# A routed mixture of experts: one list of units per engine in place of a common order, with a shorter mean, prefix count and list loads

## The chip, the core and the metric

The kernel runs on one core of a Trainium2 chip. Five engines work beside each other, each with an instruction stream of its own: TensorE (PE, its weight loads PEld), VectorE (DVE), ScalarE (ACT), GpSimd (POOL) and SyncE (SP). They wait for each other on semaphores. SBUF holds the operands, PSUM (eight banks here) the results of TensorE. The metric is the device time of one execution in microseconds (us).

## The reference, cut to what matters

x has 128 samples of 32 tokens of 128 numbers, so 4096 tokens; there are 8 experts, and each token goes to two of them.

```python
h = (x - mu) * rsqrt(var + 1e-05) * ln_g + ln_b              # over the 128 numbers of a token
h_norm = (h - h.mean(1)) * rsqrt(h.var(1) + 1e-08)           # over the 32 tokens of a sample
...                                                          # gamma, beta: a small network of the sample's subject
h = h_norm * gamma[:, None, :] + beta[:, None, :]
probs = softmax(h_flat @ router_w)
gates, idx = top_k(probs, 2); gates = gates / gates.sum(-1)
combine = zeros((N, E)).at[arange(N)[:, None], idx].add(gates)
hid = relu(einsum('nd,edf->nef', h_flat, exp_w1) + exp_b1)   # 128 -> 512
eout = einsum('nef,efd->ned', hid, exp_w2) + exp_b2          # 512 -> 128
return x + einsum('ned,ne->nd', eout, combine)
```

## The kernel before, in words

**Front.** The tokens are taken in 8 groups of 4 x 128. A group passes seven stages. STATS: mean and variance of each token (DVE L493). NORM: z = (x - mean) x rstd, two quarters on DVE (L509) and two on ACT (L383). In CENTRE the mean over a sample, made on PE by a matmul with a constant matrix `sample` (L670), is subtracted on DVE (L513); PE turns z into pZ (L679) and ACT squares it (L387). SPREAD sums the squares of each sample (DVE L516). MIX makes hT with the sample's gamma and beta (DVE L529, L530), the logits on PE (L689) and hT turned back (L694), which ACT copies twice into H (L398). CHOOSE finds the two best experts on DVE, and PE counts with six matmuls, among them those of L707, how many earlier rows chose the same expert. PLACE makes from that the row of a table in DRAM to which each token goes (`place`, L552). After groups 1, 3, 5 and 7 LIST makes a list (L570 to L599): which row and which expert each of the next tiles has.

**Tiles.** The table is cut into 71 tiles of 128 rows of one expert: 9, 25, 41 and 71 are known after the four lists. POOL sends the rows by 64 indirect DMAs (L328, eight a group). SP loads each tile back (L262). PE turns it (L716), ACT copies it to xT (L416), DVE copies the expert's weights to `w1_tile` (L609). PE makes the first product in four parts (L727), ACT adds the bias and cuts at zero (relu, L425), PE makes the second product (L741), and DVE takes it from PSUM with its bias to y (L620). POOL returns y by an indirect DMA to the token's own row (L335). There are 24 buffers of y (`Y_RING`).

**Order.** One list, `ORDER`, holds all (group, stage) units, and every engine goes through it. The first 36 units run alone (`ALONE`). Each of the other 26 is followed on each engine by one step of the tiles, in which the engine does its part of tile i, i - 1 and i - 2 (`tile_step`). As long as front units are left, tiles have four banks of PSUM (`SHARED` = 26 tiles), so tile i waits until tile i - 1 has left them. After that two halves of PSUM change about. POOL makes 32 sends, then one return and two sends in turn until all 64 are out, then returns alone. At every list SP waits until it is in SBUF, then for the sends of its groups, then it loads the tiles. Each engine that needs a tile's expert reads it into a register by one load of its own (`value_load`), one for every tile.

**End.** SP waits for all returns, loads both results of every group back (16 loads), ACT and DVE scale and add them (L449, L637, L640), and SP writes out.

Of the kernel before, what the change touches and what calls it, by code (L numbers as in the profile page):

```python
# [7 lines left out]
P = 128  # L8
# [23 lines left out]
STATS, NORM, CENTRE, SPREAD, MIX, CHOOSE, PLACE, LIST = range(8)  # L32
GATE_A, GATE_B = 8, 9
BEGINS = (0, 3, 6, 9, 13, 17, 21, 25)
ORDER = sorted((BEGINS[g] + s, g, s) for g in range(GROUPS) for s in range(LIST + 1 if g in LISTED else LIST))
ORDER = [(g, s) for _, g, s in ORDER] + [(0, GATE_A), (0, GATE_B)]

ALONE = 36

SHARED = len(ORDER) - ALONE  # L40
Y_RING, IN_RING = 24, 16
SENDS_AHEAD, SENDS_A_RETURN = 32, 2
# [6 lines left out]
def begins_phase(i):  # L49
    return i == 0 or i in TILES_BY  # L50


def conditional_moe_kernel(nc, x, ids, ln_g, ln_b, subj_emb, hyp_w1, hyp_b1, hyp_w2, hyp_b2,
# [5 lines left out]
    with ctx:  # L59
# [20 lines left out]
        sample = sb("sample", [P, P])  # L80
# [9 lines left out]
        zero_col = sb("zero_col", [P, 1])  # L90
# [30 lines left out]
        z = sb("z", [P, 2, GT, D])  # L121
        sq = sb("sq", [P, 2, GN])
# [9 lines left out]
        M = sb("M", [P, 2, GT, E])  # L132
        base = sb("base", [P, GROUPS + 1, E])
# [35 lines left out]
        pM = ps[:, 2, 0:D]  # L169
        pL, pP = ps[:, 3, 0:GT * E], ps[:, 3, 32:32 + (GT + 1) * E]  # L170
        pSeT, pHyp1, pHyp2, pSty1 = ps[0:SE, 4, 0:B], ps[0:SH, 5, 0:B], ps[0:SH, 6, 0:B], ps[0:S2, 7, 0:B]
        pGam, pBet = ps[:, 4, B:2 * B], ps[:, 5, B:2 * B]
        pB1 = ps[:, 7, 0:E * FC]
# [4 lines left out]
        def pX(i):  # L178
            return ps[:, 2 if second_half(i) else 6, 0:P]

        def pY(i):
            return ps[:, 3 if second_half(i) else 7, 0:D]

        def pHid(i, c):
            return ps[:, (0 if second_half(i) else 4) + c // 2, c % 2 * P:(c % 2 + 1) * P]

        def used_before(i):
# [3 lines left out]
        ids_in, emb_in, style_in, norm_in, router_in = (sem(n) for n in ("ids_in", "emb_in", "style_in", "norm_in", "router_in"))  # L191
        w1_in, w2_in, b1_in, b2_in = sem("w1_in"), sem("w2_in"), sem("b1_in"), sem("b2_in")
        ident_ready, sample_ready, lower_ready, tables_ready, ids_ready, filling_ready = (
            sem(n) for n in ("ident_ready", "sample_ready", "lower_ready", "tables_ready", "ids_ready", "filling_ready"))
# [4 lines left out]
        var_ready, sd_ready, rstd_ready, z_dve, z_act, mean_ps, zc_ready, zT_ps, sq_ready, vt_ready, sdt_ready = (  # L199
            sem(n) for n in ("var_ready", "sd_ready", "rstd_ready", "z_dve", "z_act", "mean_ps", "zc_ready", "zT_ps", "sq_ready", "vt_ready", "sdt_ready"))  # L200
# [25 lines left out]
        def _(sp):  # L226
# [4 lines left out]
            sp.dma_start(b_hyp1[:, :], column(hyp_b1)).then_inc(style_in, 16)  # L231
            sp.dma_start(b_hyp2[:, :], column(hyp_b2)).then_inc(style_in, 16)
            load_x(1)
            sp.dma_start(b_sty1[:, :], column(sty_b1)).then_inc(style_in, 16)
            sp.dma_start(b_gamma[:, :], column(sty_b2[0:D])).then_inc(style_in, 16)
            sp.dma_start(b_beta[:, :], column(sty_b2[D:2 * D])).then_inc(style_in, 16)
            sp.dma_start(gD[:, :], column(ln_g)).then_inc(norm_in, 16)
            sp.dma_start(bD[:, :], column(ln_b)).then_inc(norm_in, 16)
            load_x(2)
# [16 lines left out]

            def load(i):
                k = i % IN_RING
                r = sp.value_load(row_of[0:1, i:i + 1], min_val=0, max_val=TABLE_ROWS - P)
                if i >= IN_RING:  # L260
                    sp.wait_ge(loaded[k], 16 * (i // IN_RING))
                sp.dma_start(tile_in[:, i, :], rows[bass.ds(r, P), :]).then_inc(loaded[k], 16)  # L262

            for p in range(PHASES):
                new = slice(TILES_BY[p - 1] if p else 0, TILES_BY[p])
                sp.wait_ge(list_ready, p + 1)
                sp.dma_start(tile_of[:, new, :], tile_i[new, p, :]).then_inc(tiles_ready, 16)
                sp.wait_ge(tiles_ready, 16 * (p + 1))
# [19 lines left out]
        def _(pool):  # L288
            steps = [0]

            def settle(ins):
# [5 lines left out]
            pool.memset(sample[:, :], GB / N * GROUPS)  # L297
# [4 lines left out]

            settle(pool.affine_select(out=sample[:, :], in_=sample[:, :], compare_op=ALU.is_ge, fill=0.0,
                                      base=0, pattern=[[-GH, GB], [0, GH]], channel_multiplier=1))
            pool.affine_select(out=sample[:, :], in_=sample[:, :], compare_op=ALU.is_ge, fill=0.0,
                               base=GH - 1, pattern=[[GH, GB], [0, GH]], channel_multiplier=-1).then_inc(sample_ready, 1)
            pool.memset(lower[:, :], 1.0)
            pool.iota(eight_i[:, :], [[1, E]], base=0, channel_multiplier=0)
            pool.iota(first_i[:, :], [[REGION, E]], base=0, channel_multiplier=0)
            settle(pool.iota(at_i[:, :], [[0, 1]], base=0, channel_multiplier=P))  # L310
            pool.tensor_copy(eight[:, :], eight_i[:, :])
            pool.tensor_copy(base[:, 0, :], first_i[:, :])
# [27 lines left out]
            todo = TOPK * GROUPS * GT  # L340
            for s in range(SENDS_AHEAD):
                send(s)
            for i in range(NT):
                give_back(i)
                at_send = SENDS_AHEAD + SENDS_A_RETURN * i
                for s in range(min(at_send, todo), min(at_send + SENDS_A_RETURN, todo)):
                    send(s)

        @block.scalar
        def _(act):  # L350
            act.dma_start(idsB[:, :], ids.rearrange("(a b) -> a b", a=1).to_broadcast([NSUB, B])).then_inc(ids_in, 16)
            act.dma_start(emb[:, :], subj_emb).then_inc(emb_in, 16)
            act.dma_start(w_hyp1[:, :], hyp_w1).then_inc(style_in, 16)
            act.dma_start(w_hyp2[:, :], hyp_w2).then_inc(style_in, 16)
            act.dma_start(w_sty1[:, :], sty_w1).then_inc(style_in, 16)
            act.dma_start(w_sty2[:, :], sty_w2).then_inc(style_in, 16)

            act.wait_ge(hyp1_ps, 1)
            act.activation(hyp1T[:, :], pHyp1, ACT.Relu, bias=b_hyp1[:, :]).then_inc(hyp1_sb, 1)
            act.wait_ge(hyp2_ps, 1)  # L360
            act.activation(hyp2T[:, :], pHyp2, ACT.Identity, bias=b_hyp2[:, :]).then_inc(hyp2_sb, 1)
            act.wait_ge(sty1_ps, 1)
            act.activation(sty1T[:, :], pSty1, ACT.Relu, bias=b_sty1[:, :]).then_inc(sty1_sb, 1)

            def softplus():
# [7 lines left out]
            def front(g, s):  # L373
                n = g % 2
                if s == STATS:
                    if g == 0:
                        act.wait_ge(ones_ready, 1)
                    act.wait_ge(var_ready, g + 1)
                    act.activation(sd[:, g, :], mv[:, g, :, 1], ACT.Sqrt, bias=eps_ln[:, :]).then_inc(sd_ready, 1)
                elif s == NORM:  # L380
                    act.wait_ge(rstd_ready, g + 1)
                    for i in range(GT // 2, GT):
                        last = act.activation(z[:, n, i, :], X[:, g, i, :], ACT.Identity, scale=rstd[:, g, i:i + 1], bias=mrstd[:, g, i:i + 1])  # L383
                    last.then_inc(z_act, 1)
                elif s == CENTRE:
                    act.wait_ge(zT_ps, g + 1)
                    act.activation(sq[:, n, :], pZ, ACT.Square).then_inc(sq_ready, 1)  # L387
                elif s == SPREAD:
                    act.wait_ge(vt_ready, g + 1)
                    act.activation(sdt[:, n, :], vt[:, n, :], ACT.Sqrt).then_inc(sdt_ready, 1)  # L390
                    if g == 0:
                        softplus()
                elif s == MIX:
                    act.wait_ge(back_ps, g + 1)
                    if g == 0:
                        act.wait_ge(ids_ready, 1)
                    for k in range(TOPK):
                        act.activation(H[:, k, g, :, 0:D], pH.rearrange("p (i d) -> p i d", d=D), ACT.Copy).then_inc(rows_ready, 1)  # L398
                elif s == GATE_A:
                    act.wait_ge(gate_d, 1)  # L400
                    act.activation(ga[:, 1, :, :], ga[:, 0, :, :], ACT.Exp)
                    act.activation(gs[:, 1, :], gs[:, 0, :], ACT.Exp).then_inc(gate_e, 1)

            biases = {}

            def bias_at(i):
                if begins_phase(i):
# [378 lines left out]
```

## Time and profile before

| | before |
|---|---|
| median of 3 runs | 372.13 us (372.08 to 374.02) |
| the profiled execution | 371.48 us |
| its span | 369.7 us |
| busy share of the span | PE 62%, ACT 39%, DVE 38%, POOL 37% |

The span runs from the first to the last instruction that the profiler saw; the execution's time holds a little more on either side. Busy shares are means over stretches that have different limits, so no one of them names what bounds the kernel: the stretches have to be read one by one, which the rows further down are for.

### The profile page before, as it was taken

To read this page: it belongs to the slowest core of one execution; us is meant where nothing else is said; L and a number is where in the kernel's file an instruction comes from. 1 tells how busy PE (TensorE), PEld (TensorE's weight loads), DVE (VectorE), ACT (ScalarE), POOL (GpSimd) and SP (SyncE) were. 2 spreads that over 40 slices of the span, in tenths; PEclk is the share of its full clock that TensorE was granted. 3 is DMA by queue.
4 is the path that set the end of the run, shared out by engine and by line. 5 is a ranking of instruction groups with operands and counts; after the bars stand their busy time and mean duration, and the time that the engine had idled before them with its cause. 6 is when DMAs were issued, how large, how long until landed. Compare 5 with 4: busy or idle time off the path is not lost.

```text
span 369.7 us, 6551 instructions
## 1 busy us (share of the span) xinstructions
PE 230.4 (62%) x1508; PEld 216.8 (59%) x1508; DVE 139.7 (38%) x584; ACT 145.3 (39%) x458; POOL 136.6 (37%) x158
## 2 busy tenths in 40 slices
PE   2517363684685777457774279225999999999300
PEld 1416252573575766356663279125999999999200
DVE  2253646457321243143331322213334334433087
ACT  2352211020433234222342124203777777777164
POOL 4000735357036311730017302772455555555300
PEclk9999999999997587957888566755999999999855
DMA  5990101211122000112101000112233310010197
GB/s 150 342 308 15 50 21 45 72 52 51 44 73 64 29 9 8 50 50 59 39 8 50 29 2 14 51 57 59 73 95 98 94 47 29 24 35 34 56 353 279
DMA packets 25283, 27.88 MB, mean 75 GB/s; under 512 B 5586, under 2 KB 16916, under 8 KB 25247
## 3 DMA queue, kind: packets, MB, share of 16 engines
q1 hardware_dynamic: 20383, 18.82, 16.8%
q0 software_dynamic: 4320, 8.43, 6.9%
q8 instruction: 14, 0.23, 0.3%
q10 hardware_dynamic: 544, 0.22, 0.2%
q14 instruction: 22, 0.18, 0.2%
HBM read 15.94 MB, written 11.97 MB: 76 GB/s over the span
## 4 chain that ended last, share of the span: by engine, by line
PE 51%; issue 14%; DVE 12%; another core or an unknown queue 10%; ACT 6%; DMA 3%; SPq 1%; DVEq 1%; ACTq 0%; POOL 0%; POOLq 0%
PE ps L727 18%; PE ps L741 17%; PE ps L670 4%; PE ps L707 3%; PE ps L689 2%; PE ps L716 2%; DVE X L637 2%; ACT z L383 2%; PE ps L694 1%; PE ps L679 1%; DMA W<-results 1%; DVE y L620 1%; ACT H L398 1%; DVE X L640 1%
## 5 line engine op out<-in xcount | busy, mean ns | idle before, releaser
L328 POOL DMA_INDIRECT rows<-H,place x64 | 62.4, 975 | 132.1 <-DVE place L552 114.8
L425 ACT ACTIVATE hid<-ps,B 128x128 f32<-128x128 f32 x284 | 83.1, 366 | 50.5 <-remote 25.9
L741 PE MATMUL ps<-W,hid 128*128 x568 | 87.0, 303 | 20.6 <-DVE y L620 18.9
L335 POOL DMA_INDIRECT results<-y,tile_in x71 | 70.3, 991 | 77.8 <-DVE y L620 69.9
L727 PE MATMUL ps<-xT,w_tile 128*128 128x128 f32 x568 | 88.0, 304 | 17.3 <-ACT hid L425 17.3
L741 PEld LDWEIGHTS ps<-W,hid 128*128 128x128 f32 x568 | 80.2, 218 | 22.4 <-issue 22.4
L727 PEld LDWEIGHTS ps<-xT,w_tile 128*128 128x128 f32 x568 | 81.1, 219 | 18.9 <-issue 16.7
L620 DVE TENSOR_TENSOR y<-ps,B 128x128 f32<-128x128 f32 x71 | 20.7, 292 | 136.9 <-PE ps L741 76.5
L609 DVE COPY w_tile<-W 128x512 f32 x71 | 31.2, 440 | 34.5 <-PE ps L727 25.1
L689 PE MATMUL ps<-w_router,hT 128*128 128x8 f32 x64 | 14.0, 347 | 40.9 <-DVE hT L530 29.3
L689 PEld LDWEIGHTS ps<-w_router,hT 128*128 128x128 f32 x64 | 13.5, 311 | 43.5 <-issue 43.5
L416 ACT ACTIVATE xT<-ps 128x128 f32<-128x128 f32 x71 | 19.6, 276 | 40.9 <-PE ps L716 33.2
L398 ACT ACTIVATE H<-ps 128x512 f32<-128x512 f32 x16 | 8.7, 594 | 41.8 <-PE ps L694 27.5
L670 PE MATMUL ps<-z,sample 128*128 128x128 f32 x64 | 15.5, 418 | 13.4 <-ACT z L383 13.4
L670 PEld LDWEIGHTS ps<-z,sample 128*128 128x128 f32 x64 | 13.5, 311 | 15.5 <-issue 15.5
L716 PE MATMUL ps<-ident,tile_in 128*128 128x128 f32 x71 | 21.7, 305 | 0.0
L387 ACT ACTIVATE sq<-ps 128x512 f32<-128x512 f32 x8 | 4.8, 597 | 35.3 <-PE ps L679 30.1
L449 ACT ACTIVATE W<-W,gate 128x128 f32<-128x128 f32 x32 | 10.2, 390 | 10.7 <-DMA W<-results 10.5
L707 PE MATMUL ps<-M,ones 128*128 128x32 f32 (+3 forms) x64 | 13.0, 348 | 0.0
L707 PEld LDWEIGHTS ps<-M,ones 128*128 128x128 f32 x64 | 12.7, 293 | 0.0
L716 PEld LDWEIGHTS ps<-ident,tile_in 128*128 128x128 f32 x71 | 11.9, 168 | 0.1
L637 DVE SCALAR_TENSOR_TENSOR X<-W,gate,X 128x128 f32<-128x128 f32 x32 | 9.1, 344 | 7.2 <-DMA W<-results 7.2
(128 smaller groups left out, 166.9 us busy)
## 6 DMA issues: line engine op xcount, KB each, us to landing
tile_in<-rows SPq DMA_DIRECT2D x71, 64.5 KB
W<-results SPq DMA_DIRECT2D x16, 256.0 KB, 5.5
X<-in_x_dram SPq DMA_DIRECT2D x8, 256.0 KB, 4.5
W<-in_L_cond_exp_w_dram SPq DMA_DIRECT2D x1, 2048.0 KB, 11.4
out_dram<-X SPq DMA_DIRECT2D x8, 256.0 KB, 4.3
results<-y,tile_in POOLq DMA_INDIRECT x71
rows<-H,place POOLq DMA_INDIRECT x64
rows<-filling SPq DMA_DIRECT2D x8, 64.5 KB
```

Of the source, the lines that this page charges most:

```text
L328: pool.indirect_dma_start(out=rows[:, :], out_offset=bass.IndirectOffsetOnAxis(ap=place[:, g, k, i:i + 1], axis=0), in_=H[:, k, g, i, :], ...
L335: pool.indirect_dma_start(out=results[:, :], out_offset=bass.IndirectOffsetOnAxis(ap=tile_in[:, i, D:D + 1].bitcast(i32), axis=0), in_=y[: ...
L416: act.activation(xT[:, i % 2, :], pX(i), ACT.Copy).then_inc(x_sb, 1)
L425: last = act.activation(hid[:, j % 2, c, :], pHid(j, c), ACT.Relu, bias=B1[:, bass.ds(b + c, 1)])
L609: V.tensor_copy(w1_tile[:, i % 4, :], W1[:, bass.ds(w, FF)]).then_inc(w1_sb, 1)
L620: V.tensor_tensor(y[:, j % Y_RING, :], pY(j), B2[:, bass.ds(w // FC, D)], ALU.add).then_inc(y_sb, 1)
L670: last = mm(pM, sample[:, :], z[:, n, i, :], start=(i == 0), stop=(i == GT - 1))
L689: last = mm(pL[:, E * i:E * (i + 1)], hT[:, n, P * i:P * (i + 1)], w_router[:, :], start=True, stop=True)
L707: last = mm(pP[:, E * (i + 1):], ones[:, :], many(M[:, n, i, :], GT - i), start=False, stop=(i == GT - 1))
L716: nc.tensor.transpose(pX(i), tile_in[:, i, 0:D], ident[:, :]).then_inc(x_ps, 1)
L727: last = mm(pHid(i, c), w1_tile[:, i % 4, c * P:(c + 1) * P], xT[:, i % 2, :], start=True, stop=True)
L741: last = mm(pY(i), hid[:, i % 2, c, :], W2[:, bass.ds(w + c * D, D)], start=(c == 0), stop=(c == FC - 1))
```

## The change

The common order goes. Each engine gets a list of its own, written out by hand: `PE_ORDER`, `ACT_ORDER`, `DVE_ORDER`, `POOL_ORDER`. A unit is two letters and a number. Units of a group's front are on PE tr (turn of z), lg (logits), bk (turn back), ps (count); on ACT sd (deviation), za (z), sq (square), sx (deviation over a sample), rw (copies into H); on DVE st, rs, ce (mean over a sample), vt, mx, ch, pl, and li (list). Units of a tile are tu (turn), fa and fb (halves of the first product), sp (second product), ev (xT), ra and rb (relus), wc (weights copy), yb (y), sn (send) and rt (return). hp, hs, oh, tb, so, gm and ga, gb, ge are the style network, the gates and table loads. In these lists the front's units of all groups stand ahead of nearly all of the tiles' units.

The steps themselves change in these places:
- The mean over a sample is no longer a matmul. PE turns z as it is, DVE sums pZ over a sample, scales the sum and subtracts it from pZ into a new buffer zc, which ACT squares. All four quarters of z are made on ACT.
- The count of earlier rows: DVE adds the choices up along a row of four tokens (`tensor_tensor_scan` into `run`), and PE makes two matmuls instead of six.
- A list goes to `tile_of` by two DMAs (row, expert) instead of one, and the third column, the bias, is taken from the expert. Experts and rows are loaded into registers by fours (`quad`).
- The first product is two units, so that another tile's second product can stand between its halves. `SHARED` is 34, and the result of the second product has a bank for even and one for odd tiles throughout.
- Semaphore waits on the style network's inputs are split in four, ACT's function tables are loaded ahead by `preload_act_table_set`, and POOL no longer makes `sample` (four operations).

```diff
-ORDER = [(g, s) for _, g, s in ORDER] + [(0, GATE_A), (0, GATE_B)]
...
+PE_ORDER = """
+hp0 hp1 hp2 hp3 tr0 hp4 tr1 lg0 bk0 tr2 bk1 ps0 tr3 lg1 ps1 bk2 lg2 ps2 bk3 lg3 tr4 ps3 tu0 tu1 tu2 lg4 bk4 tr5 ps4 tr6 lg5 bk5
+tr7 ps5 bk6 lg6 ps6 lg7 bk7 fa0 fb0 fa1 ps7 fb1 sp0 tu3 fa2 sp1 fb2 tu4 fa3 fb3 tu5 sp2 fa4 sp3 fb4 tu6 fa5 fb5 sp4 tu7 fa6 sp5
...
+fb26 tu28 fa27 fb27 sp26 tu29 fa28 sp27 fb28 tu30 fa29 fb29 sp28 tu31 fa30 sp29 fb30 tu32 fa31 fb31 sp30 tu33 fa32 sp31 fb32 tu34
+tu35 fa33 sp32 fb33 tu36 fa34 fb34 sp33 fa35 tu37 sp34 fb35 tu38 fa36 fb36 sp35 fa37 tu39 sp36 fb37 tu40 fa38 fb38 sp37 fa39 tu41
...
+ACT_ORDER = """
+hs1 sd0 hs2 sd1 za0 hs3 tb0 za1 so0 sq0 tb1 sd2 sd3 sd4 sx0 sq1 sx1 za2 za3 rw0 rw1 sq2 sx2 sq3 rw2 sx3 rw3 za4 sd5 sd6 sq4 sx4
+ev0 ev1 za5 za6 rw4 sd7 sq5 sx5 sq6 sx6 za7 rw5 rw6 sq7 sx7 rw7 ra0 ev2 rb0 ra1 rb1 ev3 ra2 rb2 ev4 ra3 ev5 rb3 ra4 ge0 rb4 ev6
...
+DVE_ORDER = """
+oh0 hs0 st0 st1 rs0 st2 rs1 st3 ce0 st4 gm0 vt0 ce1 mx0 vt1 rs2 rs3 mx1 ch0 ce2 pl0 vt2 ce3 ch1 mx2 pl1 vt3 li0 ch2 mx3 pl2 rs4
+st5 st6 ch3 ce4 pl3 vt4 li1 mx4 rs5 rs6 st7 ch4 ce5 pl4 vt5 ce6 mx5 vt6 rs7 ch5 mx6 pl5 ce7 li2 ch6 vt7 pl6 mx7 wc0 wc1 wc2 ch7
+wc3 wc4 pl7 wc5 li3 yb0 yb1 wc6 wc7 yb2 ga0 yb3 wc8 gb0 wc9 yb4 yb5 wc10 wc11 yb6 yb7 wc12 wc13 yb8 yb9 wc14 wc15 yb10 yb11 wc16
...
+POOL_ORDER = """
+sn0 sn1 sn2 sn3 sn4 sn5 sn6 sn7 sn8 sn9 sn10 sn11 sn12 sn13 sn14 sn15 sn16 sn17 sn18 sn19 sn20 sn21 sn22 sn23 sn24 sn25 sn26 sn27
...
+sn54 sn55 sn56 sn57 sn58 sn59 sn60 sn61 sn62 sn63 rt0 rt1 rt2 rt3 rt4 rt5 rt6 rt7 rt8 rt9 rt10 rt11 rt12 rt13 rt14 rt15 rt16 rt17
...
-SENDS_AHEAD, SENDS_A_RETURN = 32, 2
+
+SHARED = 34
...
+                settle(V.tensor_reduce(zsum[:, n, 0, :], of_sample(pZ), AX.XY, ALU.add))
+                settle(V.tensor_scalar(zsum[:, n, 1, :], zsum[:, n, 0, :], 1.0 / T, None, ALU.mult))
+                V.tensor_tensor(by_sample(zc[:, n, :]), by_sample(pZ), spread(zsum[:, n, 1, :]), ALU.subtract).then_inc(zc_ready, 1)
...
+                mm(pP[:, 0:E], lower[:, :], run[:, g % 2, :, GT - 1], start=True, stop=True)
+                mm(pP[:, E:2 * E], ones[:, :], run[:, g % 2, :, GT - 1], start=True, stop=True).then_inc(pos_ps, 1)
...
+                for f in range(2):
+                    sp.dma_start(tile_of[:, f, new.start + LEAD:new.stop + LEAD], tile_i[new, p, f:f + 1]).then_inc(tiles_ready, 16)
+                sp.wait_ge(tiles_ready, 32 * (p + 1))
```

## Rows read from the trace of the kernel before

**Rows 1.** Windows: start:end length, PE, PEld, DVE, ACT, POOL busy, clock, DMA share, GB/s.

```profile
0.00:94.00 94.00, 45.19 (x182) 37.96 (x182) 46.43 (x249) 23.54 (x48) 35.25 (x55) 1.00 0.36 109
...
94.00:257.00 163.00, 97.45 (x553) 91.40 (x554) 46.59 (x207) 47.98 (x154) 54.76 (x56) 0.73 0.13 38
...
257.00:345.00 88.00, 87.77 (x775) 87.39 (x773) 32.30 (x89) 63.61 (x224) 44.58 (x45) 0.99 0.20 58
```

**Rows 2.** Busy times in one group's length of the front, the same view.

```profile
30.00:45.40 15.40, 8.59 (x36) 7.54 (x36) 7.46 (x38) 2.95 (x8) 6.91 (x7) 1.00 0.08 26
```

**Rows 3.** Timeline of the front: start, length, engine, line, operation, [idle before <- releaser].

```profile
52.09 0.60 ACT L387 ACTIVATE sq<-ps 128x512 f32<-128x512 f32 x1 [5.98 <-PE ps L679]
...
59.71 1.85 PE L689 MATMUL ps<-w_router,hT 128*128 128x8 f32 x8 [7.65 <-issue]
```

**Rows 4.** Timeline, one tile of the third stretch.

```profile
301.86 0.27 PE L716 MATMUL ps<-ident,tile_in 128*128 128x128 f32 x1
...
301.96 1.06 PE L727 MATMUL ps<-xT,w_tile 128*128 128x128 f32 x8
...
302.76 1.14 ACT L425 ACTIVATE hid<-ps,B 128x128 f32<-128x128 f32 x4 [0.32 <-PE ps L727]
...
303.75 0.27 PE L716 MATMUL ps<-ident,tile_in 128*128 128x128 f32 x1
```

**Rows 5.** Timeline, a second product and the taking of its result.

```profile
149.95 1.06 PE L741 MATMUL ps<-W,hid 128*128 x8
...
156.21 0.29 DVE L620 TENSOR_TENSOR y<-ps,B 128x128 f32<-128x128 f32 x1 [7.52 <-remote]
```

**Rows 6.** Busy times in a run of indirect DMAs and in the third stretch.

```profile
151.00:162.60 11.60, 3.56 (x19) 2.78 (x17) 3.48 (x19) 0.90 (x3) 7.78 (x8) 0.75 0.16 53
...
264.00:300.00 36.00, 36.00 (x325) 36.00 (x324) 13.79 (x38) 26.79 (x96) 18.64 (x20) 1.00 0.33 91
```

**Rows 7.** Groups of instructions by line: busy us, mean ns | idle before and its releasers.

```profile
L509 DVE TENSOR_SCALAR z<-X,mv,rstd 128x128 f32<-128x128 f32 x16 | 4.9, 351 | 0.0
...
L513 DVE TENSOR_TENSOR z<-z,ps 128x512 f32<-128x512 f32 x8 | 5.5, 683 | 12.8 <-PE ps L670 12.8
...
L516 DVE TENSOR_REDUCE vz<-sq 128x16 f32<-128x512 f32 x8 | 5.4, 680 | 5.0 <-ACT sq L387 5.0
...
L529 DVE TENSOR_TENSOR hT<-ps,A 128x512 f32<-128x512 f32 x8 | 5.5, 691 | 0.3
...
L589 DVE TENSOR_TENSOR_SCAN seg_end<-ones,seg 128x8 f32<-128x8 f32 (+3 forms) x4 | 0.8, 200 | 0.1
...
L383 ACT ACTIVATE z<-X,mrstd,rstd 128x128 f32<-128x128 f32 x16 | 7.0, 487 | 4.2 <-DVE mrstd L507 3.7 <-issue 0.4
...
L609 DVE COPY w_tile<-W 128x512 f32 x71 | 31.2, 440 | 34.5 <-PE ps L727 25.1 <-issue 8.9
...
L328 POOL DMA_INDIRECT rows<-H,place x64 | 62.4, 975 | 132.1 <-DVE place L552 114.8 <-issue 17.4
```

**Rows 8.** Timeline, adds on DVE in the front, without a send and with one.

```profile
24.47 0.69 DVE L529 TENSOR_TENSOR hT<-ps,A 128x512 f32<-128x512 f32 x1
...
25.20 0.69 DVE L530 TENSOR_TENSOR hT<-hT,betaT 128x512 f32<-128x512 f32 x1
...
40.56 0.74 DVE L530 TENSOR_TENSOR hT<-hT,betaT 128x512 f32<-128x512 f32 x1
```

**Rows 9.** Timeline, the start of the first group's statistics.

```profile
4.86 0.85 DVE L493 BATCH_NORM_STATS2 stats<-X 128x6 f32<-128x128 f32 x4
```

**Rows 10.** The waits: engine, line <- releaser: us in total, times, longest.

```profile
POOL rows L328 <- issue: 17.4, 57, 0.3
```

**Rows 11.** Timeline, a first product at the lower clock level.

```profile
253.73 2.04 PE L727 MATMUL ps<-xT,w_tile 128*128 128x128 f32 x8 [7.98 <-ACT hid L425]
```

**Rows 12.** Timeline, the last result taken and the last work of the span.

```profile
345.15 0.29 DVE L620 TENSOR_TENSOR y<-ps,B 128x128 f32<-128x128 f32 x1 [0.26 <-PE ps L741]
...
366.54 0.69 DVE L640 TENSOR_TENSOR X<-X,W 128x512 f32<-128x512 f32 x1
```

More of the change, by code:

```diff
@@ L338, in give_back @@
                                         bounds_check=limit, oob_is_err=False).then_inc(returned[i % Y_RING], 16)
[L340 to L347, printed above, removed]
+            do = {"sn": send, "rt": give_back}
+            for unit in POOL_ORDER.split():
+                do[unit[:2]](int(unit[2:]))
         @block.scalar
@@ L445, in _ @@
+            do = {"hs": style, "tb": tables, "so": softplus, "sd": deviation, "za": normalise, "sq": square, "sx": deviation_t,
+                  "rw": rows_out, "ge": gates, "ev": turned_out, "ra": first_relu, "rb": second_relu}
+            for unit in ACT_ORDER.split():
+                do[unit[:2]](int(unit[2:]))
             act.wait_ge(gate_ready, 1)
@@ L485, in gamma, with statistics @@
                 settle(V.tensor_scalar(GG[:, :], gam[:, 3, :], EPS_SP, gD[:, 0:1], ALU.add, ALU.mult))
-            def front(g, s):
+            def statistics(g):
+                dve.wait_ge(x_in[g], 16)
+                for i in range(GT):
+                    last = V.bn_stats(stats[:, g % 2, i, :], X[:, g, i, :])
+                settle(last)
+                for i in range(GT):
+                    last = V.bn_aggr(mv[:, g, i, :], stats[:, g % 2, i, :])
+                last.then_inc(var_ready, 1)
@@ new lines, in choose @@
+                settle(last)
+                for k in range(TOPK):
+                    last = V.tensor_tensor(mk[:, n, k, :, :], over(eight[:, :], GT), ix[:, n, :, k:k + 1].to_broadcast([P, GT, E]), ALU.is_equal)
+                settle(last)
+                settle(V.tensor_tensor(M[:, n, :, :].rearrange("p e i -> p i e"), mk[:, n, 0, :, :], mk[:, n, 1, :, :], ALU.add))
+                flat = lambda ap: ap.rearrange("p e i -> p (e i)")
+                V.tensor_tensor_scan(flat(run[:, n, :, :]), flat(again[:, :, :]), flat(M[:, n, :, :]), 0.0, ALU.mult, ALU.add).then_inc(m_ready, 1)
@@ new lines, in places @@
+            def places(g):
+                n = g % 2
+                dve.wait_ge(pos_ps, g + 1)
+                settle(V.tensor_tensor(base[:, g + 1, :, :], pP.rearrange("p (a e) -> p a e", e=E), over(base[:, g, 1, :], 2), ALU.add))
+                settle(V.tensor_tensor(nth[:, :, :], run[:, n, :, :], base[:, g + 1, 0, :].rearrange("p (e a) -> p e a", a=1).to_broadcast([P, E, GT]), ALU.add))
+                row = nth[:, :, :].rearrange("p (a e) i -> p a i e", a=1).to_broadcast([P, TOPK, GT, E])
+                settle(V.tensor_tensor(prod[:, :, :, :], mk[:, n, :, :, :], row, ALU.mult))
+                with nc.allow_low_precision(reason="sums of whole numbers below 2 ** 24 are exact in fp32, and as integers"):
+                    V.tensor_reduce(place[:, g, :, :], prod[:, :, :, :], AX.X, ALU.add).then_inc(place_ready, 1)
@@ L633, in _ @@
+            do = {"oh": one_hot_of, "hs": embedded, "gm": gamma, "st": statistics, "rs": reciprocals, "ce": centre, "vt": variance_t,
+                  "mx": mix, "ch": choose, "pl": places, "li": list_tiles, "ga": gate_input, "gb": gates, "wc": weights, "yb": tile_result}
+            for unit in DVE_ORDER.split():
+                do[unit[:2]](int(unit[2:]))
             dve.wait_ge(gate_ready, 1)
@@ new lines, in turn_z, with logits @@
+            def turn_z(g):
+                if g == 0:
+                    pe.wait_ge(ident_ready, 1)
+                else:
+                    pe.wait_ge(zc_ready, g)
+                pe.wait_ge(z_ready, g + 1)
+                for i in range(GT):
+                    last = nc.tensor.transpose(pZ[:, P * i:P * (i + 1)], z[:, g % 2, i, :], ident[:, :])
+                last.then_inc(zT_ps, 1)
+            def logits(g):
+                if g == 0:
+                    pe.wait_ge(router_in, 16)
+                else:
+                    pe.wait_ge(place_ready, g)
+                pe.wait_ge(h_ready, g + 1)
+                for i in range(GT):
+                    last = mm(pL[:, E * i:E * (i + 1)], hT[:, g % 2, P * i:P * (i + 1)], w_router[:, :], start=True, stop=True)
+                last.then_inc(logit_ps, 1)
```

646 lines of the change are left out of this document (312 added, 334 removed).

## The prediction

> **What bounds the kernel now.** I read the busy times of the stages first, then the timeline inside a stage, then the waits and the table of lines. The span falls into four stretches [rows 1]: the front alone to 94 us, 26 tiles woven into the front of groups 4 to 7 until 257, the other 45 tiles until 345, and an end of 24.7 us. In the first two no engine is full: DVE works 46 of 94 us, then 47 of 163; PE 97 of those 163. Only in the third is PE full, 88 of 88 us.
>
> Why is the front not full? One group takes 15.4 us and DVE works 7.46 of them [rows 2]. The timeline shows the chain: ACT stands 5.98 us before its square and PE 7.65 us before the logits [rows 3], since nearly everything waits for the one group in hand. The third stretch is the opposite: one turn of rows to the next is 301.86 to 303.75, so 1.89 us a tile, of which the turn takes 0.1 and each product about 0.89; ACT's four relus take 1.14 and start 0.80 after the first product does [rows 4].
>
> The second stretch is slow for a third reason. A second product runs from 149.95 to 151.01, yet DVE takes its result at 156.21, and that wait ends on something the profile can't name ("remote") [rows 5]. The windows show when: in 151.00 to 162.60 POOL is busy 7.78 us with 8 indirect DMAs, and PE gets 19 matmul passes through, about one tile of 17; in 264 to 300, with POOL busy half of the time, PE gets 325 [rows 6]. So while POOL runs indirect DMAs without a pause, PE's marks of completion reach the others several us late. I can't name the cause, only where it stands.
>
> **The change part by part.** *Order.* All eight groups go through before tile products begin, two or three groups in flight, so I cost the front as DVE's work laid end to end. From 7.46 a group I take the two halves of z (2 x 0.35) and the subtraction of the mean (0.68), and add the sum over a sample (like the sum of squares, 0.68), its scaling (0.2), a subtraction from PSUM (like the product into hT, 0.69), a scan (0.20) and one more small add (0.2) [rows 7]: 8.05. A step that waits for the one before it starts 0.04 after its end (24.47 + 0.69 to 25.20, [rows 8]); some 26 such steps make 1.0, so 9.1 a group, 72.8 for eight. The four lists are about 14 steps of 0.20 + 0.04 each, 13.4 together. Five style operations, each like a quarter of z, make 1.7, six weight copies that stand between them 6 x 0.44 = 2.6. The first statistics start at 4.86 [rows 9]; for late inputs and the first group's chain I allow 1.5. Sum: 4.9 + 72.8 + 13.4 + 1.7 + 2.6 + 1.5 = 96.9 us. Bounds: busy time alone gives 88; above, a group stays between 9.1 and its 15.4 of now, and I let 12 stand for that (120).
>
> *What moves to other engines.* ACT makes all four quarters of z, 4 x 0.49 instead of two [rows 7]; that is 1 us more a group on an engine busy 23.5 of 94 us [rows 1], and z is made one or two groups ahead, so nothing on the path. PE loses the mean's and most of the count's matmuls, work that lay beside DVE. The split of the style semaphores, the preloaded function tables, and POOL's four missing operations at the start lie inside the first group's chain: between 0 and 3 us, taken as 0 (the 1.5 above holds the rest). Loads of list values by fours save register work on SP, ACT, PE and DVE; at 1.89 us a tile PE is the bound already [rows 4], so nothing. If they cost instead, the second DMA of a list does, behind which only loads wait that are wanted tens of us later.
>
> *PE's turn of tiles 0 to 2 ahead of the logits of group 4.* PE then waits there for the first 16 sends and a load. The sends can start at about 30 us (some 25 us of DVE work precede the first places) and one takes 0.975 + 0.305 = 1.28 us [rows 7, 10], so the 16th ends near 51 and the rows are in near 55. DVE offers group 4's hT at about 60. Cover 5 us, cost nothing; beyond that each us late is a us lost.
>
> *Sends all ahead of returns.* 64 x 1.28 = 82 us from 30: POOL is busy without a pause until 112, and returns of the tiles done by then follow at once. Tile 41, the first that needs the last sends, comes near 180, so the sends themselves are covered by 65 us, and 24 buffers of y cover the late returns (tile 24 comes near 145).
>
> *Tiles.* From DVE's last list at 97 the third tile's result can be taken. Tiles up to 33 have one set of PSUM for the first product: in each half, product (0.45), 0.35 until the relu, two relus (0.6) and a restart must pass before the next tile's half. Laid against PE's order of two tiles (half, half, second product, turn, half, second product, half, turn) the first of the halves fits, and one second half comes 0.4 before its PSUM is free, to which I add 0.16 for the restart: two tiles take 3.79 + 0.56 = 4.35, 2.17 a tile. 32 x 2.17 = 69.4; the other 36 at 1.90 are 68.4; the last second product 0.9. A dense start runs at the lower of the two clock levels (eight passes in 2.04 us at 253.73 [rows 11] against 1.06 in [rows 4]); some 1.5 tiles at that level cost 1.8 us more each, 2.5. So the last y starts at 97.4 + 69.4 + 68.4 + 0.9 + 2.5 + 0.2 = 238.8, and the end, which the change doesn't touch, is 369.7 - 345.15 = 24.6 [rows 12]: span 263.4. The profiled execution took 371.48 for a span of 369.7, so 1.8 more: 265.2.
>
> *Late marks.* From about 103 us PE runs densely while POOL still has sends, and then six or seven returns at 1.3 us, until about 121. By [rows 6] a tile then takes about 12 us, so 1.5 tiles pass instead of 8: 6.5 x 2.17 = 14 us. Bounds 0 and 20. It ends by itself: once tiles stop, POOL runs out of returns. I take 14, as every long unbroken run of POOL beside tiles has it in the trace: 279.2, and since the profiled execution lies 0.65 under the median of the three runs, **280 us**.
>
> *A rule that speaks against it.* Adds of two SBUF tensors on DVE take 0.69 us without a send beside them and 0.74 with one [rows 8]. The Trainium skill (SBUF — State Buffer, "SBUF: two separate sides") says that DVE and GpSimd share a port pair, and that the one that comes first keeps it for its whole instruction. By that rule, if each send read SBUF for all of its time, about nine DVE steps of a group would wait 0.4 us each, 29 us for the front, and the time would be 309. The rows show a tenth of that for the one operation, so I give it 3 in 100 and count it with the longer front below.
>
> **The rivals.** *No late marks* (0.25): the front's runs of eight sends show nothing of the kind, and the order may be what matters there (sends and returns mixed). Then 266. *Longer front* (0.12): late marks, or the port, reach the front too, which now lies under sends from 30 us on; DVE's steps find their inputs late, a group costs 12 us instead of 9.1: 280 + 23 = 303. *Low clock in the single-buffered tiles* (0.05): if its gaps of 0.56 in 4.35 us keep PE at the lower level, 34 tiles take 3.65 (twice the passes) instead of 2.17: 280 + 50 = 330. *The order doesn't hold* (0.03): a unit put ahead isn't ready and holds its engine, first of all PE at tile 0's turn; if the rows come at 80 instead of 55, the front shifts by 20: 300. *Slower* (0.03): the front's marks on PE (turn, logits, turn back, places) come late for all of the send run. The price is 5.2 us a mark [rows 5]; to lose the 106 us that lie between 265 and 371 it takes 15 us in each of seven groups, so three late marks with nothing of another group between them. Against it: sends stop when places stop, and in the front of now eight sends in a row left DVE's takings on time. It would give 375.
>
> **How the numbers follow.** The forecast of 280 has 0.52. The range reaches to the rival without late marks, with 4 us for a shorter front, and to the longer front: 262 to 305; outside lie low clock, slower and the tails, under 2 in 10. Half a per cent is about what a measurement of this kernel can tell from no change: faster by more 0.96, within it 0.01, slower by more 0.03.
>
> **What would show it.** DVE over 85% busy between 20 and 95 us; the last list near 97; 64 sends at 1.28 us from 30 to 112; first products from about 92; then a stretch to about 121 with few passes on PE and waits put down to "remote"; turns at 2.1 to 2.2 us until tile 33 and 1.9 after it; an unchanged end of 24.6. It is wrong if DVE idles in the front for inputs, if PE stays at eight passes in 2 us past 130, if POOL's run of returns lasts beyond 130 us, or if PE stands long at tile 0's turn.

## The result, and the profile after

The changed kernel takes 324.93 us (median of 10 runs, 321.43 to 327.29), the kernel before beside it 371.62: a ratio of 0.874 (95% interval 0.870 to 0.879). So it is faster, by 47 us where 92 were forecast, and the time lies 20 us above the range. Ratios leave out executions that took over 1.5% longer than the fastest of the same kernel. The profiled execution took 323.78 us for a span of 322.0.

The page of the kernel after: span, busy times, and DVE, POOL in 40 slices.

```profile
span 322.0 us, 6256 instructions
PE 198.4 (62%) x1380; PEld 179.5 (56%) x1380; DVE 145.9 (45%) x599; ACT 144.6 (45%) x472; POOL 137.1 (43%) x155
DVE  4898815547878415043223222223333333231196
POOL 3003772763557736623334424434444444444200
```

DVE was to be full until 97 us (slice 12). It has holes instead (slices 6 to 9 and 14 to 17 of the 40), where POOL stands at 6 or 7 for the most part.

Busy windows of the kernel after, columns as in [rows 1]: the front, the tiles with one set of PSUM, those with two.

```profile
0.00:127.00 127.00, 52.42 (x220) 44.77 (x221) 80.47 (x414) 39.22 (x96) 61.20 (x80) 1.00 0.37 108
127.00:221.00 94.00, 70.90 (x553) 65.04 (x553) 25.89 (x78) 47.42 (x167) 38.13 (x38) 0.95 0.22 60
221.00:299.00 78.00, 75.03 (x612) 69.65 (x610) 25.47 (x70) 47.72 (x178) 36.78 (x37) 1.00 0.09 28
```

The four corners of the sum in DVE's timeline: the end of the last list, the results of tiles 2, 34 and 70.

```profile
126.93 0.15 DVE L683 TENSOR_SCALAR tile_i<-tile_no 128x1 int32<-128x1 f32 x1
...
139.58 0.29 DVE L706 TENSOR_TENSOR y<-ps,B 128x128 f32<-128x128 f32 x1 [1.66 <-PE ps L826]
...
221.96 0.29 DVE L706 TENSOR_TENSOR y<-ps,B 128x128 f32<-128x128 f32 x1 [0.80 <-PE ps L826]
...
298.71 0.29 DVE L706 TENSOR_TENSOR y<-ps,B 128x128 f32<-128x128 f32 x1 [1.43 <-PE ps L826]
```

| term | forecast | after | difference |
|---|---|---|---|
| last list ends | 96.9 | 127.1 | +30.2 |
| from there to the third result, late marks in it | 0.5 + 2.5 + 14 | 12.5 | -4.5 |
| 32 tiles, one set of PSUM | 69.4 | 82.4 | +13.0 |
| 36 tiles, two sets | 69.5 | 76.7 | +7.2 |
| end | 24.6 | 23.3 | -1.3 |
| span | 277.4 | 322.0 | +44.6 |

Where the front lost its 30 us is seen on DVE alone. Its timeline beside the first 16 sends:

```profile
39.20 0.18 DVE L617 COPY L<-ps 128x32 f32<-128x32 f32 x1
39.41 0.37 DVE L619 MAX8 m<-L 128x8 f32<-128x8 f32 x4
41.34 0.09 DVE L622 MATCH_VALUE_LOAD ix<-m,L 128x8 f32 x1 [1.56 <-remote]
...
47.08 0.29 DVE L625 TENSOR_TENSOR mk<-eight,ix 128x32 f32<-128x32 f32 x2 [4.81 <-remote]
...
50.67 0.17 DVE L602 TENSOR_TENSOR A<-A,GG 128x16 f32<-128x16 f32 x1 [1.06 <-DVE A L601]
```

Each of these waits is for an instruction of DVE's own, which had ended 1 to 5 us before; until 39.8 us such a wait took 0.03 to 0.04, as in [rows 8]. The sends run from 28.97 to 49.1 without a pause. The same happens at 59 to 76 and 105 to 126 us.

### The profile page after: what moved, and what is told of

It is laid out like the page before. It is cut to its first block, busy times and chain, and to the rows that moved or that the text cites. A ratio compares the mean times of both kernels' runs of the same rounds, so it can differ in the third digit from the quotient of the medians.

```text
span 322.0 us, 6256 instructions
## 1 busy us (share of the span) xinstructions
PE 198.4 (62%) x1380; PEld 179.5 (56%) x1380; DVE 145.9 (45%) x599; ACT 144.6 (45%) x472; POOL 137.1 (43%) x155
## 4 chain that ended last, share of the span: by engine, by line
PE 38%; DVE 26%; issue 14%; another core or an unknown queue 6%; ACT 5%; DMA 3%; DVEq 2%; SPq 2%; ACTq 2%; POOL 0%; POOLq 0%
PE ps L826 19%; PE ps L807 17%; ACT hid L483 3%; DVE X L717 2%; DVEq L693 2%; DVE vz L594 2%; DVE zsum L581 2%; DVE zc L583 2%; PE ps L795 1%; DVE hT L606 1%; DVE ix L622 1%; DVE stats L560 1%; DMA X<-in_x_dram 1%; DVE X L720 1%
## 5 line engine op out<-in xcount | busy, mean ns | idle before, releaser
L483 ACT ACTIVATE hid<-ps,B 128x128 f32<-128x128 f32 x284 | 88.7, 370 | 74.7 <-PE ps L807 51.7
L807 PEld LDWEIGHTS ps<-xT,w_tile 128*128 128x128 f32 x568 | 75.8, 198 | 28.0 <-issue 12.0
L826 PE MATMUL ps<-W,hid 128*128 x568 | 81.0, 287 | 10.9 <-ACT hid L483 6.2
L826 PEld LDWEIGHTS ps<-W,hid 128*128 128x128 f32 x568 | 71.2, 197 | 17.8 <-issue 17.7
L795 PE MATMUL ps<-ident,tile_in 128*128 128x128 f32 x71 | 20.1, 286 | 4.6 <-issue 4.6
L782 PE MATMUL ps<-run,lower 128*128 128x8 f32 x16 | 4.4, 351 | 25.7 <-DVE run L629 20.3
L782 PEld LDWEIGHTS ps<-run,lower 128*128 128x128 f32 x16 | 4.1, 316 | 27.2 <-DVE run L629 21.3
L435 ACT ACTIVATE z<-X,mrstd,rstd 128x128 f32<-128x128 f32 x32 | 12.9, 482 | 7.1 <-DVE mrstd L569 6.9
L774 PE MATMUL ps<-ident,hT 128*128 128x128 f32 x32 | 8.8, 429 | 6.0 <-DVE hT L607 4.7
L756 PE MATMUL ps<-ident,z 128*128 128x128 f32 x32 | 8.7, 427 | 4.7 <-DVE zc L583 2.3
```

Source lines behind the costliest of these rows:

```text
L435: last = act.activation(z[:, g % 2, i, :], X[:, g, i, :], ACT.Identity, scale=rstd[:, g, i:i + 1], bias=mrstd[:, g, i:i + 1])
L483: last = act.activation(hid[:, i % 2, c, :], pHid(i, c), ACT.Relu, bias=B1[:, bass.ds(w // P + c, 1)])
L795: nc.tensor.transpose(pX(i), tile_in[:, i, 0:D], ident[:, :]).then_inc(x_ps, 1)
L807: last = mm(pHid(i, c), w1_tile[:, i % 4, c * P:(c + 1) * P], xT[:, i % 2, :], start=True, stop=True)
L826: last = mm(pY(i), hid[:, i % 2, c, :], W2[:, bass.ds(w + c * D, D)], start=(c == 0), stop=(c == FC - 1))
```

## The experiments

Ratios are against the kernel before, run beside each. A time without an interval is that of one execution.

**e1_single_loads**

```diff
-LEAD, QUAD = 3, 4
+LEAD, QUAD = 3, 1
```

> Every engine loads a tile's row or expert into a register by itself again (QUAD = 1 instead of 4); all else as in the changed kernel. Theory (the load by fours holds up PE's in-order stream in one lump, the 1.28 us before every fourth second product): the results of tiles 2 to 33 come every 2.2 us instead of 2.62, those of 33 to 70 every 2.0 instead of 2.10, and the time falls by 13 + 4 = 17 us, to about 308. Rival (the period of four tiles is that of the four weight buffers, or of the hand-made order): 2.62 and 2.10 stay, 325. Second rival (single loads cost more in sum): over 325.

322.48 us, ratio 0.871 (0.865 to 0.878): no change that can be told. Results of tiles 2 to 33 came every 2.47 us (142.07 to 218.53), the period of four gone; tiles 33 to 70 every 2.14. Its front was 1.1 us longer, its third result 2.5 later. So the theory's 13 us of the first stretch were 5, and the second lost 1: single loads cost as well, and theory and rivals each held in part.

**e2_pause** (a settled fill of a scratch tile behind every send and return)

```diff
+                settle(pool.memset(rest[:, :], 0.0))
```

> After each indirect DMA, POOL fills 512 numbers of a scratch tile and waits for it, so that sends and returns come some 1.9 us apart instead of 1.27. Theory (an unbroken run of indirect DMAs makes the other engines' marks and waits late): the stalls of DVE at 41 to 52, 59 to 76 and 105 to 126 us go, the first tile's result comes near 103 instead of 127, and the time falls by 20 to 30 us, to about 300. Rival (the late marks come from the list DMAs and tile loads, or from instruction fetches, which stand in the same places): the first result stays at 127, 325.

295.64 us, ratio 0.802 (0.797 to 0.806), 29 us less than the change alone (27 by the ratios). POOL's timeline; and on DVE the instruction that waited 4.81 us in the changed kernel, and the one long wait that is left in the front:

```profile
32.60 0.98 POOL L377 DMA_INDIRECT rows<-H,place  x1 [0.28 <-POOL rest L379]
33.58 0.51 POOL L379 MEMSET rest<- 1x512 f32 x1
34.37 0.96 POOL L377 DMA_INDIRECT rows<-H,place  x1 [0.28 <-POOL rest L379]
```

```profile
41.12 0.29 DVE L628 TENSOR_TENSOR mk<-eight,ix 128x32 f32<-128x32 f32 x2
...
68.55 0.19 DVE L620 COPY L<-ps 128x32 f32<-128x32 f32 x1 [8.89 <-PE ps L769]
```

POOL is busy for longer than in the changed kernel (the fills are work too), only its indirect DMAs are 1.77 us apart instead of 1.27, and the list ends at 107.8. So it is not POOL's work as such. The 8.89 us are the turns of tiles 0 to 2 ahead of the logits, whose cover the prediction named: the sends are slower now.

**e3_sends_after**

```diff
-                    pool.wait_ge(place_ready, g + 1)
+                    pool.wait_ge(place_ready, GROUPS)
...
-ps3 tu0 tu1 tu2 lg4
+ps3 lg4
...
-bk7 fa0 fb0 fa1 ps7 fb1
+bk7 ps7 tu0 tu1 tu2 fa0 fb0 fa1 fb1
```

ACT's xT of tiles 0 and 1 and DVE's weight copies of tiles 3 to 5 go behind the front as well.

> No send starts before the places of the last group are made, and PE's turns of tiles 0 to 2 go behind the front. Its own time is of no interest (the sends are no longer hidden); the front is. Theory (the front is DVE's work end to end, and only the sends beside it made it longer): DVE's last list ends between 92 and 100 us, with no wait of DVE over 0.5 us between 25 us and there. Rival (the sum for DVE was too small, or the order leaves DVE waiting for PE and ACT): the last list ends after 110 us without any send beside it.

DVE's timeline, end of the last list and a result:

```profile
94.58 0.15 DVE L683 TENSOR_SCALAR tile_i<-tile_no 128x1 int32<-128x1 f32 x1
...
170.81 0.29 DVE L706 TENSOR_TENSOR y<-ps,B 128x128 f32<-128x128 f32 x1 [22.36 <-remote]
```

Without sends the front ends at 94.7: the sum of DVE's work (96.9) was right to about 1 us, since three weight copies of 0.43 that the sum has in the front stand behind it here. Four waits there are over 0.5 us, none over 1.3, so that detail of the expectation missed. Then 64 sends stand in one run from 92 to 173, and waits of DVE on marks grow to 22 us: the line above takes a product that PE ended at 132.6. 369.22 us.

**e4_two_halves**

```diff
-SHARED = 34
+SHARED = 3
```

> SHARED = 3 instead of 34: from tile 3 on two halves of PSUM change about. Theory (the single set costs the tiles up to 33 their pace): tiles 3 to 33 come every 2.10 us as those behind them do, 30 x 0.5 = 15 us less, about 310. Rival (the loads by fours and the waits for weights set the pace there): 2.6 stays, 325.

314.98 us, ratio 0.854 (0.849 to 0.860). Tiles 2 to 33 every 2.43 us (140.11 to 215.39): of the 0.52 us between 2.62 and 2.10 the single set is 0.19, the rest stays. That is 6 of the 10 us; most of the others lie in tiles 33 to 70, which came every 2.01 us here, with the order and the returns of the changed kernel. Why was not followed up.

**e5_pool_order**

```diff
-sn31 sn32 sn33 sn34 sn35
+sn31 rt0 sn32 sn33 rt1 sn34 sn35 rt2
```

> The changed kernel with the POOL order of before: 32 sends, then one return and two sends in turn, then returns. Theory (late marks follow an unbroken run of POOL, wherever it stands): the stalls of the first 32 sends stay (41 to 52 and 59 to 76 us), those between 91 and 126 go, so the first result comes near 112 instead of 127; but from there one return and two sends take 3.9 us a tile, POOL runs without a break for some 16 tiles, and the stalls come back there: time within 10 us of the changed kernel's 324. Rival (only the sends ahead of the tiles do harm): the 15 us won in the front stay, 309.

338.36 us: the last list ended at 113.7, but tiles 2 to 33 came every 3.82 us (116.86 to 235.20). The stalls moved to where POOL's run went, and cost more there than expected (14 us over the changed kernel's 324 where at most 10 were).

**e6_short_break** (e2 with 32 numbers)

```diff
-        rest = sb("rest", [1, 512])
+        rest = sb("rest", [1, 32])
```

> The pause behind each indirect DMA cut from 512 numbers to 32 (some 0.1 us and a wait for it in place of 0.51): DMAs some 1.35 us apart, against 1.27 without and 1.76 with the long pause. Theory of the rate (the marks get late because indirect DMAs come faster than something takes them): most of the stalls are back, the first result comes after 120, time above 315. Rival (any break in POOL's run is enough): first result before 108 and time near 296.

314.13 us, last list at 120.7: a break as such does not do it, at 1.36 us from one DMA to the next.

**e7_pause_turns** (e2 with the order of e3 on PE, ACT and DVE)

> The long pause, and PE's turns of tiles 0 to 2 behind the front (with ACT's two copies of them, and the weights of tiles 3 and 4 behind the last list). With the pause alone DVE waited 8.89 us at 68.55 for the logits of group 4, which stand behind those turns. Theory: that wait goes, the last list ends near 98 instead of 107.8, and the time falls by 9 us from the 295.6 of the pause alone, to 287. Rival (the first tiles then start later, and what the front wins is lost there): 293 to 296.

295.34 us, ratio 0.795 (0.791 to 0.800). The list ended at 97.5, ten us earlier, and the time stayed: the rival. What was late next e8 showed.

**e8_pause_turns_halves**

```diff
-SHARED = 34
+SHARED = 4
...
-fa5 fb5 sp4 tu7 fa6 sp5 fb6 tu8
+fa5 tu7 sp4 fb5 tu8 fa6 fb6 sp5
```

> The run before it, with SHARED = 4 and the order that the changed kernel has behind tile 34 (two turns ahead of the products) already from tile 3. Theory (the single set of PSUM and its order cost the tiles up to 33 their pace): tiles 4 to 33 come every 2.0 us instead of 2.6, 29 x 0.6 = 17 us less than the run before it, about 270. Rival (loads by fours set the pace there too): 2.4 a tile as with SHARED = 3 alone, 281.

296.14 us, ratio 0.795 (0.791 to 0.798). Tiles 9 to 29 came every 2.04 us, as the theory has it, but the time stayed. DVE's and POOL's timelines say why:

```profile
247.44 0.29 DVE L686 TENSOR_TENSOR y<-ps,B 128x128 f32<-128x128 f32 x1 [0.76 <-PE ps L806]
```

```profile
271.35 0.98 POOL L362 DMA_INDIRECT results<-y,tile_in  x1 [0.28 <-POOL rest L366]
```

The last return starts 24 us behind the last result: 135 indirect DMAs at 1.77 us had become the bound.

**e9_returns_faster, e10_returns_unbroken** (e8, with 160 numbers and with nothing behind a return)

```diff
-                settle(pool.memset(rest[:, :], 0.0))
+                settle(pool.memset(rest[:, 0:160], 0.0))
```

> The run with the pause, the turns behind the front and two halves of PSUM from tile 4, but only 160 numbers filled behind a return (sends keep 512). In that run POOL had become the last: the last result came at 247.4 and the span ended at 294.8, since 135 indirect DMAs of 1.77 us take until 268. Theory: returns at 1.5 us from 143 us on end at 250, right behind the last result; span about 273, time about 275. Rival (at 1.5 us the marks get late again, as at 1.35): tiles between 143 and 180 us come every 3 us or more, time over 285.

> The same with no pause behind a return. At 143 us some 19 results wait, so POOL returns without a break until it has caught up. Theory (an unbroken run makes marks late beside tiles too): a stall of 5 to 15 us between 150 and 200, as the prediction priced it at 14 for the changed kernel; time 280 to 290. Rival (late marks belong to sends, not to returns): no stall, returns end with the tiles, 273.

302.76 us (ratio 0.815, 0.811 to 0.818) and 303.40: with returns 1.46 or 1.28 us apart from 144 us on, tiles 20 to 23 took 33 us in e9, tile 21 alone 22.8 in e10. So returns do it as sends do: e9's rival held, and e10's theory, though with a longer stall than its 15 us. In e9 the first late mark comes with the second return: its first two, and DVE's wait for a product that ended at 146.5:

```profile
144.24 1.00 POOL L362 DMA_INDIRECT results<-y,tile_in  x1 [0.28 <-POOL rest L356]
...
145.71 0.99 POOL L362 DMA_INDIRECT results<-y,tile_in  x1 [0.28 <-POOL rest L366]
...
150.23 0.29 DVE L686 TENSOR_TENSOR y<-ps,B 128x128 f32<-128x128 f32 x1 [4.71 <-remote]
```

**e11_load_early**

```diff
                 last.then_inc(y_ps, 1)
+                if i + 1 < NT and begins_quad(i + 1) and not begins_phase(i + 1):
+                    pe_experts(i + 1)
```

> The changed kernel; only PE loads a four of experts right behind the second product of the tile before, under which it can hide, instead of ahead of its own second product. Theory (these loads, 0.33 + 4 x 0.17 us and what lies between, are the 1.28 us in which PE stands before every fourth second product): results of tiles 2 to 33 every 2.3 to 2.4 us instead of 2.62, 7 to 10 us less than the changed kernel's 324. Rival (ACT's and DVE's loads of the same fours stand in the same turn and take its place): 2.5 to 2.6, no change of time over 2 us.

326.28 us, ratio 0.877 (0.871 to 0.884): tiles 2 to 33 at 2.54, but 33 to 70 at 2.23 instead of 2.10. The first stretch won 2.5 us, the second lost 4.6: PE's load costs as much behind the second product. The time is the rival's, by another way.

**e12_rest_by_eights** (five fills behind every eighth send and every eighth return)

```diff
+                for _ in range(5 if s % 8 == 7 else 0):
+                    settle(pool.memset(rest[:, :], 0.0))
```

> The changed kernel with the same mean pause, but given in one piece: five fills of 512 numbers behind every eighth indirect DMA, none between. Theory of the mean rate (something fills up over many indirect DMAs and a pause of 4 us empties it as eight of 0.5 do): first result before 110, time within 4 us of the 295.6 with single pauses. Rival (eight in a row already make marks late): waits of DVE of a microsecond and more at the end of every eight, first result after 114.

318.49 us, so the theory of the mean rate missed. The list ended at 107.6, as in e2, but not for e2's reason: there 8.89 us of it were the wait for the turns, here that wait is 1.61, and waits of DVE on late marks, 0.4 to 2.4 us each, make some 8. So eight in a row already cost something in the front, less than an unbroken run, and beside tiles much more (from tile 2's result to tile 8's 35.9 us).

**e13, e15, e18: the limit** (e8 with 320, 416 and 250 numbers; e18 also with single loads and, from tile 5 on, the order of e16)

```diff
-        rest = sb("rest", [1, 512])
+        rest = sb("rest", [1, 320])
```

> The run with turns behind the front and two halves from tile 4, all pauses 320 numbers instead of 512: indirect DMAs 1.60 us apart instead of 1.77. Theory A (what matters is the spacing, and 1.60 is wide enough): no stall, 135 x 1.60 from 29 on end at 246, as the tiles do; span 271, time 273. Theory B (the limit lies above 1.60): stalls of 5 us and more from about 120 on, time over 285.

> The same with 416 numbers: 1.68 us apart. No stall by either theory, or few; POOL ends at 29 + 135 x 1.68 = 256, the span at 281, time 283. If 1.60 is wide enough, this one is 10 us slower than that; if not, this one is the faster.

> The run at 1.60 us with all pauses cut to 250 numbers (1.54 us), single loads of experts, and the tiles from 5 on in the order of the kernel before. If 1.54 is wide enough: tiles every 1.90 us, last result near 237, POOL's last return near 240, span 263, time 265. If it is not: stalls of 5 us and more from about 120 us on, time over 276, and the limit lies between 1.54 and 1.60.

At 1.60 us: **276.19 us, ratio 0.747 (0.742 to 0.753)**, the fastest of all. At 1.68: 286.66 (0.776, 0.770 to 0.782). At 1.54, though its tiles without a stall come every 1.90 us: 282.68 (0.760, 0.756 to 0.764); its front is clean (list at 94.6), and stalls of 2 to 5 us begin at 99, as the tiles do. The run at 1.60, DVE:

```profile
96.27 0.15 DVE L663 TENSOR_SCALAR tile_i<-tile_no 128x1 int32<-128x1 f32 x1
...
246.87 0.29 DVE L686 TENSOR_TENSOR y<-ps,B 128x128 f32<-128x128 f32 x1 [0.76 <-issue]
```

**e14_before_pause** (the pause of e2 in the kernel before)

> The kernel before, its order and all, with the pause of 512 numbers behind each indirect DMA. Theory (its own stalls at 112, 151, 197 and 231 us have the same cause): the four go, some 4 + 12 + 13 + 22 = 51 us, time near 320. Rival (its second stretch is slow for the single set of PSUM and the chain of the front): within 10 us of 372.

344.5 to 352.4 us in four executions, ratio 0.939 (0.927 to 0.950): some 23 us instead of 51, so neither theory nor rival. In its profile (the one at 352.4 us) no wait of DVE ends on "remote" any more, the last list ends at 212.0 where it was 233.1, and the last result comes 38 us earlier than in the kernel before (345.15 in [rows 12]). About half of that is lost again, as in e8: the last return starts 20 us behind it.

```profile
306.76 0.29 DVE L623 TENSOR_TENSOR y<-ps,B 128x128 f32<-128x128 f32 x1 [0.99 <-PE ps L744]
...
327.32 0.98 POOL L337 DMA_INDIRECT results<-y,tile_in  x1 [0.28 <-POOL rest L341]
```

The second stretch still takes some 130 of its 163 us, so most of its length is not late marks.

**e16_tiles_as_before, e17_tiles_as_before_single** (e17: also QUAD = 1)

```diff
-fa35 tu37 sp34 fb35 tu38 fa36 fb36 sp35
+fa35 fb35 sp34 tu37 fa36 fb36 sp35 tu38
```

> The changed kernel, in which the units of the tiles from 35 on stand in the order of the kernel before (turn, first product of the tile before, second product of the one before that; relus and copies likewise). Theory (the order with the second product one tile behind leaves PE waiting for the relus): results of tiles 36 to 70 every 1.90 us instead of 2.10, 7 us less, 317. Rival (the loads by fours set it): 2.05 to 2.10 stays, 324. The front and the tiles up to 34 are as in the changed kernel.

> The same, and each engine loads a tile's row or expert by itself again. If the order alone made the 0.2 us, the pace is 1.90 as in the run beside it; if the loads by fours did, it is 1.90 here and 2.05 there; if single loads cost something as well, it is above 1.90 in both.

318.39 and 312.86 us. Results of tiles 38 and 68, after and e17:

```profile
230.53 0.29 DVE L706 TENSOR_TENSOR y<-ps,B 128x128 f32<-128x128 f32 x1 [1.55 <-PE ps L826]
...
294.39 0.29 DVE L706 TENSOR_TENSOR y<-ps,B 128x128 f32<-128x128 f32 x1 [1.16 <-PE ps L826]
```

```profile
227.65 0.29 DVE L679 TENSOR_TENSOR y<-ps,B 128x128 f32<-128x128 f32 x1 [0.56 <-PE ps L799]
...
284.52 0.29 DVE L679 TENSOR_TENSOR y<-ps,B 128x128 f32<-128x128 f32 x1 [1.59 <-PE ps L799]
```

Over 30 tiles: 2.13 after, 1.96 in e16 (230.94 to 289.61), 1.90 in e17. The order costs 0.17 a tile, the loads by fours 0.06, one execution each.

## Why the prediction was wrong

*The front as DVE's work end to end* was sized right: 94.7 us without sends, 96.4 with sends 1.60 us apart (e13; in both three weight copies, 1.3 us, stand behind the list), 96.9 forecast. Its lower bound of 88 is 86 by its own terms; nothing hangs on it.

*Late marks* is the step that failed. The prediction saw them in [rows 5, 6], took long unbroken runs of POOL as their condition, and then counted them only from 103 us on, "as every long unbroken run of POOL beside tiles has it", although by its own sum the sends would run unbroken from 30 us. What came in its place: waits from 39.8 us on, with the ninth send, and the last list at 127.1 instead of 96.9; with the DMAs set apart and the turns behind the front, at 97.5 (e7). Dense tiles are not needed for it. Beside them it came sooner: in the kernel before, the late mark of [rows 5] follows on four indirect DMAs (146.01 to 149.85) that had 14.93 us without one ahead of them, in e9 on two returns. What spoke for the prediction's reading, that eight sends in a row did no harm in the front before, was a fact of eight sends. The rival of the longer front had the mechanism, with 23 us against some 30, and a chance of 0.12.

*The port* was not it. DVE's busy time in the front of e3, and in the two parts of that of the kernel after:

```profile
20.00:95.00 75.00, 36.34 (x153) 31.65 (x153) 64.28 (x335) 23.79 (x57) 2.42 (x3) 1.00 0.12 34
```

```profile
20.00:95.00 75.00, 30.83 (x127) 26.02 (x128) 48.50 (x246) 21.22 (x53) 38.85 (x40) 1.00 0.31 87
95.00:127.00 32.00, 15.37 (x75) 14.84 (x74) 17.82 (x92) 6.47 (x18) 19.50 (x20) 1.00 0.23 65
```

64.3 against 48.5 + 17.8 = 66.3 us: beside the sends DVE's instructions take 2 us more, and 1.1 of that is in weight copies, of which e3 has two fewer there. The 30 us went into DVE's waits, and the wait of 4.81 is longer than three whole sends. The Trainium skill (SBUF — State Buffer, "SBUF: two separate sides") lets one of DVE and GpSimd hold the shared port for a whole instruction. These rows do not show the 29 us that the prediction worked out from that rule.

*Tiles with one set of PSUM.* 2.17 a tile held for every second pair (results of tiles 18 to 20: 182.15 to 186.48, 4.33 us); the other pairs took 6.04 (186.48 to 192.52). The term that failed is that of the loads of list values by fours, which the prediction took as nothing. In the kernel after PE's weight loads stand 1.28 us ahead of the second product of every fourth tile. The weight loads, and the load of four experts that stands in line ahead of them (L819: one load, four register operations, four asserts):

```profile
177.93 0.97 PEld L826 LDWEIGHTS ps<-W,hid 128*128 128x128 f32 x8 [1.28 <-issue]
```

```profile
L819 PEldq FUSED_REGOPS  x4: 146/148/151, 176.6 to 177.4; - x4
L819 PEldq SEQ_ASSERT  x4: 18/18/18, 176.8 to 177.6; - x4
L819 PEldq TENSOR_LOAD <-tile_of x1: 328/328/328, 176.2 to 176.2; - x1
```

They take PE's stream from 176.2 to 177.6, while four passes that were issued before run out at 176.8. In the kernel before one load a tile lay under 0.89 us of a product [rows 4]; four in a row do not. The difference between the two kinds of pair, 1.71 us for eight times, makes the 13 us of the table. That all of it is PE's load is not shown: taking it out of this place won 2.5 us (e11), and the loads of ACT and DVE stand in the same turn. Single loads save 5 us in this stretch (e1), two sets 6 (e4), and two sets with an order with two turns ahead and spaced DMAs bring it to 2.04 a tile with the loads by fours kept (e8).

*Tiles with two sets.* 1.90 was read from an order in which each second product stands behind the whole first product of the next tile. In the new one every other second product stands between the halves of it (`fa35 tu37 sp34 fb35`), so ACT has less time for the relus; that PE waits for them there is argued, that the order costs is measured. The prediction costed the PSUM of this stretch and not its order: 0.17 of the 0.23 us (e16, e17).

*Right:* the turns of tiles 0 to 2 cost nothing in the kernel after, if only because DVE was late too; POOL's spacing of 1.28 (1.26 within a run); an end that does not change, 23.3 against 24.6. The rival of the low clock did not come: 0.95 was granted in the tiles with one set.

*Open.* What holds the marks up was not found. Transfers are not late: the packets of a send end 0.9 us behind its instruction on POOL inside the stalls (46.89 to 47.85, last packet 48.79) as ahead of them (30.44 to 31.40, 32.32). Tiles 33 to 70 come at 2.10 here, but at 2.00 or 2.01 with the same order in e2, e3 and e4, two of them without spaced returns; this was not followed up, and it may be a part of the order's 0.17.

## What to carry to other kernels

Count how far apart a queue's indirect DMAs stand over the whole run, not only whether their engine has time: moving all of them ahead of the work that they feed made the marks that other engines wait for late, and a pause of 0.5 us behind each took 29 us off, where the new order had taken 47. When an order puts work of one kind in one lump (four register loads, 64 sends), ask for each lump what it lay under while it was spread. And take a stage's pace only from rows that have the order which it will have.

## What the runs showed of the hardware

| spacing of indirect DMAs | late marks |
|---|---|
| 1.27 us (after, e3) | yes, in the front from the ninth on; waits up to 22 us in a run of 64 |
| 1.27, beside tiles (before, 146 us) | yes, with the fourth |
| 1.36 (e6) | yes |
| 1.46 (returns of e9, beside tiles) | yes, with the second |
| 1.54 (e18) | not in the front; from 99 us on, when the tiles begin |
| 1.60, 1.68, 1.77 (e13, e15, e2) | no stall over 2 us put down to "remote" |

So beside the tiles of these kernels the limit lies between 1.54 and 1.60 us. The front bore some 45 sends at 1.54 without a late mark, and not those at 1.36; whether e18 became late for its tiles or for the number of its sends, no run separates. How many DMAs it takes is no fixed number: nine, four and two in the rows above. The marks seen late are PE's, for which DVE and ACT wait, and those that DVE gives itself. That ACT's come late too is not shown: in e3 PE starts a turn 0.05 us after ACT's copy out of the same bank (173.64 and 173.69), beside waits of over 20 us on marks of PE.
